# Queries by TensorE from transposed states, and the first half's decay on VectorE, in a recurrent block with experts

## What was changed

The states, keys and differences of a half lie interleaved (column, then group) instead of one group after the other. The decayed state of the first half is one product on VectorE, between the first half's delta and its outer product; ScalarE keeps the two pieces of the second half. The PQ product, its row sums and the broadcast of queries by DMA go. In their place, for every 4 steps, TensorE transposes four states into PSUM, ScalarE copies them to SBUF in two pieces, and TensorE multiplies each by a block matrix of queries (16 columns); ScalarE takes the wanted blocks out, 8 copies a tile. Gate products move to the odd slot of their step, behind the second outer product. Many background slots are renumbered.

```diff
-FIRST_GATE, GATE_EVERY = 44, 2
+FIRST_GATE, GATE_EVERY = 40, 2
...
-    return gate_at(p, e) - (1 if fast else 3)
+    return gate_at(p, e) - (1 if fast else 2)
...
 # TensorE
-                            if 2 * gate_at(p, e) == 2 * STEPS * k + slot:
+                            if 2 * gate_at(p, e) + 1 == 2 * STEPS * k + slot:
...
-                for c in range(part * N // parts, (part + 1) * N // parts):
-                    ins = pe.matmul(cell_ps[:, G * first:G * (first + steps)],
-                                    IDENT[:], PQ[:, first // HALF, c, first % HALF:first % HALF + steps, :],
-                                    start=(c == 0), stop=(c == N - 1))
+            def turn(j, b):
+                if j + b > 0:
+                    pe.wait_ge(turned_copied, 2 * (j * NBATCH + b))
+                pe.wait_ge(s_done, j * 2 * STEPS + 2 * BATCH * (b + 1) + 2)
+                for i in range(BATCH):
+                    ins = pe.transpose(turned_ps[:, P * i:P * i + P], SR[:, (b * BATCH + i) % RING, 2:130], IDENT[:])
+                ins.then_inc(turned, 1)
+            def ask(j, b):
...
+                pe.wait_ge(turned_copied, 2 * (j * NBATCH + b + 1))
+                for i in range(BATCH):
+                    t = b * BATCH + i
+                    ins = pe.matmul(asked_ps[:, 16 * (t % HALF):16 * (t % HALF) + 16], ST[:, b % 2, i, :],
+                                    QBLK[:, j % 2, t, :, :], start=True, stop=True)
+                ins.then_inc(asked, 1)
...
 # ScalarE
+            def turned_copy(j, b, half):
...
+                act.copy(ST[:, b % 2, 2 * half:2 * half + 2, :].rearrange("p i m -> p (i m)"),
+                         turned_ps[:, 256 * half:256 * half + 256]).then_inc(turned_copied, 1)
...
-                g = 2 * h + hh
-                ins = act.activation(QS[h][:, hh, :], SR[:, (t - 1) % RING, g, 0:N], ACT.Identity,
-                                     scale=beta[:, hh, h, t:t + 1])
+                ins = act.activation(QS[:, 1, :, hh], half_of(SR, (t - 1) % RING, 1).rearrange("p (j g) -> p g j", g=2)[:, hh, :], ACT.Identity,
+                                     scale=BN[j % 2][:, hh, 1, t:t + 1])
...
 # VectorE
-                for g in (2 * h, 2 * h + 1):
-                    ins = dve.tensor_tensor_reduce(PR[:, g, :], SR[:, (t - 1) % RING, g, :], KB[:, t, g, :], 1.0, 0.0,
-                                                   ALU.mult, ALU.add, DEL[:, g:g + 1])
+                for hh in range(2):
+                    g = 2 * h + hh
+                    ins = dve.tensor_tensor_reduce(PR[:, g, :], rows_of(SR, (t - 1) % RING, h)[:, hh, :], rows_of(KB, t, h)[:, hh, :],
+                                                   1.0, 0.0, ALU.mult, ALU.add, DEL[:, g:g + 1])
...
+            def decayed(j, t):
...
+                dve.tensor_tensor(QS[:, 0, :, :], half_of(SR, (t - 1) % RING, 0).rearrange("p (j g) -> p j g", g=2),
+                                  BN[j % 2][:, :, 0, t].unsqueeze(1).to_broadcast([P, N, 2]), ALU.mult).then_inc(decayed_done[0], 1)
...
-            def times_q(j, t):
...
-                dve.tensor_tensor(PQ[:, t // HALF, :, t % HALF, :].rearrange("p n g -> p g n"), SR[:, t % RING, :, 0:N], QB[:, t, :, :], ALU.mult).then_inc(pq_done, 1)
...
                     if there(j):
                         delta(j, t, 0)
                     background(k, 2 * t)
                     if there(j):
+                        decayed(j, t)
                         outer(j, t, 0)
                         delta(j, t, 1)
                         add(j, t, 0)
+                        outer(j, t, 1)
                     background(k, 2 * t + 1)
                     if there(j):
-                        outer(j, t, 1)
-                        if there(before[0]):
-                            times_q(*before)
                         add(j, t, 1)
```

More of the change, by code:

```diff
@@ L116, in route_slots, with turn_at, copies_at, ask_at @@
     return ROUTE_DVE, ROUTE_PE, ROUTE_ACT
[L119 to L125, removed]
+BATCH = 4
+NBATCH = STEPS // BATCH
+PER_HALF = NBATCH // 2
+def turn_at(b):
+    return 2 * (BATCH * b + BATCH + 1)
+def copies_at(b):
+    return 2 * (BATCH * b + BATCH + 3), 2 * (BATCH * b + BATCH + 5)
+def ask_at(b):
+    return 2 * (BATCH * b + BATCH + 7)
+TAKES = ((82, 84, 85, 86), (18, 20, 21, 22))
+CELL_SILU, CELL_PRODUCT, CELL_MATMUL, CELL_SUM = (88, 24), (95, 27), 28, 29
+SUMS_AFTER = 39
+INPUTS_DVE = (83, 84, 87, 91, 103, 107, 108, 111)
+INPUTS_PE = (92, 94, 98, 102)
+INPUTS_ACT = (93, 97, 101, 105, 109, 113, 117)
+QUERIES_PE, QUERIES_ACT = 112, (118, 121, 122, 125)
 PLACE_V = {2: ((1, 0), (1, 1))} | {STARTS[r] - 6 + 2 * b: ((r, b),) for r in range(2, NGRP) for b in range(B)}
 GD, GT, GA = 11, 3, 3
-PD, PP, PT, PA = 8, 2, 4, 8
+PD, PP, PT, PA = 8, 2, 4, 7
 def macaron_program(nc, x, w_in, w_k, w_v, w_q, w_beta, b_beta, w_out, cent, ebias, ws_up, ws_down, w_up, w_down,
-                    out, key_rows, query_rows):
+                    out, key_rows):
     with ExitStack() as ctx:
@@ L229, in macaron_program @@
         pd, pp, pt, pa = sem("pd"), sem("pp"), sem("pt"), sem("pa")
-        k_stored, q_stored, v_placed = (sem(s) for s in ("k_stored", "q_stored", "v_placed"))
+        k_stored, v_placed = sem("k_stored"), sem("v_placed")
         kb_in = [sem(f"kb_in{r}") for r in range(NGRP)]
[L232 to L238, removed]
+        query_blocks_cleared, queries_up, queries_placed = (sem(s) for s in (
+            "query_blocks_cleared", "queries_up", "queries_placed"))
+        delta_done, outer_done, u_done, s_done = (sem(s) for s in (
+            "delta_done", "outer_done", "u_done", "s_done"))
+        decayed_done = [sem("decayed_done0"), sem("decayed_done1")]
+        turned, turned_copied, asked, sq_taken = (sem(s) for s in ("turned", "turned_copied", "asked", "sq_taken"))
+        osilu_done, co_done, y_done, x2_done = (sem(s) for s in (
+            "osilu_done", "co_done", "y_done", "x2_done"))
+        mask_built = sem("mask_built")
         carried = sem("carried")
@@ L257, in us_of, with rows_of, half_of, absolute @@
             return us, slice(us[0], us[-1] + 1), slice(P * us[0], P * us[-1] + P)
-        def g_of(h):
-            return slice(2 * h, 2 * h + 2)
-        QS = [qs_ps[:, 0:2 * N].rearrange("p (g w) -> p g w", w=N), QS1[:]]
+        def rows_of(tile, i, h):
+            return tile[:, i, 66 * h:66 * h + 66].rearrange("p (j g) -> p g j", g=2)
+        def half_of(tile, i, h):
+            return tile[:, i, 2 + 64 * h:66 + 64 * h]
+        def absolute(j, slot):
+            return (j + 1) * 2 * STEPS + slot
         block = ctx.enter_context(nc.Block())
@@ L296, in iteration @@
                 if there(k):
[L298 to L305, removed]
+                    sp.wait_ge(pd, k * PD + 8)
@@ L306, in iteration @@
+                    for b in range(B):
+                        sp.dma_start(key_rows[:, :, 66 * b:66 * b + 66].rearrange("s t w -> t s w"),
+                                     KT[b * STEPS:(b + 1) * STEPS, :, 2 * b:2 * b + 66]).then_inc(k_stored, 16)
+                    sp.wait_ge(k_stored, 32 * (k + 1))
                     for r in range(NGRP):
                         if there(k - 1):
[L309 to L317, removed]
+                            sp.wait_ge(outer_done, (k - 1) * 2 * STEPS + 2 * STARTS[r + 1])
+                        steps = slice(STARTS[r], STARTS[r + 1])
+                        for s in range(4):
+                            sp.dma_start(KB[N * s:N * s + N, steps, :].rearrange("p t w -> p (t w)"),
+                                         key_rows[s, steps].rearrange("t w -> (t w)").partition_broadcast(N)).then_inc(kb_in[r], 16)
@@ L450, in cell_inputs, with queries @@
                     ins.then_inc(pt, 1)
[L452 to L459, removed]
-                for c in range(part * N // parts, (part + 1) * N // parts):
-                    ins = pe.matmul(cell_ps[:, G * first:G * (first + steps)],
-                                    IDENT[:], PQ[:, first // HALF, c, first % HALF:first % HALF + steps, :],
-                                    start=(c == 0), stop=(c == N - 1))
-                if part == parts - 1:
-                    ins.then_inc(sq_done if steps == HALF else third_quarter_summed, 1)
+            def queries(k):
+                pe.wait_ge(pd, (k + 1) * PD)
+                for c in range(4):
+                    ins = pe.matmul(kq_ps[:, P * c:P * c + P], WQ[:, c, :], XP[:], start=True, stop=True)
+                ins.then_inc(queries_up, 1)
+            def turn(j, b):
[6 more added lines that the diff above has]
+            def ask(j, b):
+                if b == 0:
+                    pe.wait_ge(queries_placed, G * (j + 1))
+                if b % PER_HALF == 0 and j + b > 0:
+                    pe.wait_ge(sq_taken, 4 * (2 * j + b // PER_HALF))
+                pe.wait_ge(turned_copied, 2 * (j * NBATCH + b + 1))
[4 more added lines that the diff above has]
+                ins.then_inc(asked, 1)
```

(116 more changed lines are left out.)

140 lines of the change are left out of this document (61 added, 79 removed).

## What the kernel has to compute

```python
x = x + 0.5 * ffn(layernorm(x))      # 64 experts, top 8, and a shared one
x = x + attn(layernorm(x))
x = x + 0.5 * ffn(layernorm(x))

# attn, batch 2, 1024 steps, 8 heads, state S of 32 x 32 per head
def step(S, inp):
    k, v, q, beta = inp
    kn = k / (jnp.linalg.norm(k, axis=-1, keepdims=True) + 1e-06)
    retrieved = jnp.einsum('bhij,bhj->bhi', S, kn)
    delta = v - retrieved
    S = jnp.tanh(beta[..., None] * S + delta[..., None] * kn[..., None, :])
    Sq = jnp.einsum('bhij,bhj->bhi', S, q)
    out = Sq * jax.nn.silu(Sq)
    return (S, out)
```

## The kernel as it stood

| what | value |
|---|---|
| time, median of 3 runs | 1635.13 us (1633.56 to 1635.73) |
| the profiled execution: its time, its span | 1634.09 us, 1632.3 us |
| VectorE (DVE) busy | 1542.7 us, 95% of the span |
| ScalarE (ACT) busy | 1522.7 us, 93% |
| TensorE matmul (PE) busy | 1166.0 us, 71% |
| chain that ended last | DVE 56%, ACT 25%, issue 13%, PE 5% |
| PQ products on VectorE | 1024, 375 ns each |
| decayed states on ScalarE | 4096, 281 to 308 ns each |
| HBM read, mean DMA rate | 142.41 MB, 92 GB/s |

### Profiler output for the unedited kernel

The page is one execution under the profiler, slowest core; times in us unless marked ns, Lnnn a source line. Parts: engine busy times, 40 slices in busy tenths (PEclk is TensorE's granted clock), DMA queues, the critical chain, the costliest instruction groups (busy, mean ns, idle before and its releaser), DMA issues.

```text
span 1632.3 us, 39678 instructions
## 1 busy us (share of the span) xinstructions
PE 1166.0 (71%) x7132; PEld 1011.1 (62%) x7132; DVE 1542.7 (95%) x14445; ACT 1522.7 (93%) x7187; POOL 49.5 (3%) x59
## 2 busy tenths in 40 slices
PE   6576667777667777667777766777776777766686
PEld 6475556666556666556666655666665666656576
DVE  4699999999999999999999999999999999999993
ACT  3699999999999999999999999999999999999992
POOL 0000000000000000000000000000000000000000
PEclk9577699999999999999999999999999999997797
DMA  5634519072450906336090632709154180824500
GB/s 129 140 78 92 128 27 193 5 160 58 95 127 16 206 4 150 68 77 144 10 207 10 134 85 57 165 5 194 28 111 107 36 186 4 175 44 103 119 2 5
DMA packets 84975, 150.32 MB, mean 92 GB/s; under 512 B 55088, under 2 KB 64240, under 8 KB 72432
## 3 DMA queue, kind: packets, MB, share of 16 engines
q1 hardware_dynamic: 84720, 147.77, 41.8%
HBM read 142.41 MB, written 5.31 MB: 90 GB/s over the span
## 4 chain that ended last, share of the span: by engine, by line
DVE 56%; ACT 25%; issue 13%; PE 5%; SPq 1%; DMA 0%; POOL 0%; DVEq 0%; POOLq 0%; ACTq 0%
DVE PR L847 14%; DVE UU L859 12%; DVE WT L853 10%; ACT QS L606 7%; ACT SR L613 7%; DVE HG L806 7%; ACT qs_ps L606 6%; DVE PQ L867 4%; DVE DEL L847 4%; ACT HS L537 2%; PE acc_ps L428 1%; DVE xn L702 1%; PE up L396 1%; PE up L403 1%; SPq L316 0%
## 5 line engine op out<-in xcount | busy, mean ns | idle before, releaser
L396 PE MATMUL up<-XT,WU 128*128 128x256 f32 (+1 forms) x1152 | 367.4, 403 | 394.2 <-DVE HG L806 388.7
L847 DVE CUSTOM_DVE_ANT_0 PR<-SR,KB 128x33 f32<-128x33 f32 x4096 | 619.5, 189 | 14.6 <-ACT KB L596 5.6
L606 ACT ACTIVATE qs_ps<-SR,BN 128x32 f32<-128x32 f32 x2048 | 574.9, 281 | 8.9
L613 ACT ACTIVATE SR<-UU 128x64 f32<-128x64 f32 x2048 | 513.8, 251 | 27.9 <-DVE UU L859 11.7
L606 ACT ACTIVATE QS<-SR,BN 128x32 f32<-128x32 f32 x2048 | 532.5, 308 | 0.0
L396 PEld LDWEIGHTS up<-XT,WU 128*128 128x128 f32 x1152 | 183.5, 200 | 474.3 <-DVE HG L806 467.7
L853 DVE TENSOR_TENSOR WT<-KB,DEL 128x64 f32<-128x64 f32 x2048 | 444.3, 217 | 6.7
L867 DVE TENSOR_TENSOR PQ<-SR,QB 128x128 f32<-128x128 f32 x1024 | 383.7, 375 | 0.6 <-ACT SR L613 0.3
L428 PE MATMUL acc_ps<-WD,HG 128*128 128x128 f32 x2048 | 341.5, 283 | 13.6 <-DVE HG L806 13.5
L428 PEld LDWEIGHTS acc_ps<-WD,HG 128*128 128x128 f32 x2048 | 317.5, 197 | 41.3 <-DVE HG L806 20.5
L847 DVE DVE_READ_ACCUMULATOR2_ANT DEL<- 128x1 f32 x4096 | 339.6, 83 | 1.4 <-issue 0.4
(11 more groups left out here) (96 smaller groups left out, 532.6 us busy)
## 6 DMA issues: line engine op xcount, KB each, us to landing
KB<-key_rows SPq DMA_DIRECT2D x192, 264.0 KB, 14.7
QB<-query_rows SPq DMA_DIRECT2D x192, 256.0 KB, 17.6
KB<-key_rows SPq DMA_DIRECT2D x64, 198.0 KB, 3.8
QB<-query_rows SPq DMA_DIRECT2D x64, 192.0 KB, 5.6
KB<-key_rows SPq DMA_DIRECT2D x64, 66.0 KB, 2.2
QB<-query_rows SPq DMA_DIRECT2D x64, 64.0 KB, 2.1
key_rows<-KT SPq DMA_DIRECT2D x64, 33.0 KB, 2.3
WU<-in_w_up SPq DMA_DIRECT2D x4, 512.0 KB, 6.8
```

Of the source, the lines that this page charges most:

```text
L396: ins = pe.matmul(to[:, cols], WU[:, e, :, :], XT[p % 2][:, both, :], start=True, stop=True)
L606: ins = act.activation(QS[h][:, hh, :], SR[:, (t - 1) % RING, g, 0:N], ACT.Identity, scale=beta[:, hh, h, t:t + 1])
L613: act.activation(SR[:, t % RING, g_of(h), 0:N], UU[:, g_of(h), :], ACT.Tanh).then_inc(s_done, 1)
L847: ins = dve.tensor_tensor_reduce(PR[:, g, :], SR[:, (t - 1) % RING, g, :], KB[:, t, g, :], 1.0, 0.0, ALU.mult, ALU.add, DEL[:, g:g + 1])
```

## Measured

New time over old: 1.0125, so slower.

| what | before | after |
|---|---|---|
| time, median of 4 runs | 1635.43 us | 1656.05 us (1653.67 to 1658.43) |
| ratio, after to before | | 1.0125 (95% interval 1.0113 to 1.0138) |
| profiled execution: time, span | 1634.09, 1632.3 us | 1656.54, 1654.7 us |
| VectorE busy | 1542.7 us (95%) | 1492.4 us (90%) |
| ScalarE busy | 1522.7 us (93%) | 1437.8 us (87%) |

The kernel became 1.25% slower although VectorE and ScalarE both have less to do. The steady stretch shows it too; this row of the windows view of the changed kernel answers to the earlier trace rows.

What follows compares the result with a forecast made beforehand. VectorE was taken to bound the steady stage: 0.08 us saved in a step without a gate and 0.07 with one, 77 us in 16 tiles, less some 10 given back, made 1568 us, range 1528 to 1622.

Steps and rivals of the forecast that it cites:

- VectorE bounds the steady stage, and the sum goes by its issue intervals: Steady tile of 96 us: VectorE busy 94.35, ScalarE 93.44, TensorE 69.31, so savings were summed from VectorE's issue intervals.
- Some 10 us are given back, for the first half's tanh and smaller background work: Some 10 us lost: the next step needs that tanh almost at once, and smaller background work no longer hides.
- ScalarE ends clearly below VectorE, so its added work costs nothing: ScalarE loses two of four decayed halves a step, gains half a transposed copy, ends clearly below VectorE; no time given.
- TensorE's new work is of similar load and off the path: TensorE swaps row sums for transposes and narrow products of similar load, off the path; no time given.
- The strongest way to the other side is slower stride-2 reads: Interleaved states slow four delta reductions by 0.03 us each, costing 123 us against 67, near 1690 us; slower overall 0.11.
- Gates behind the second outer product are no loss: In a gate step, 0.13 us lost behind the second outer product, 0.20 won ahead of the first; net 0.07 saved.

## Looking back

### Why the prediction was wrong

The main cause of the slower time is ScalarE's load in some twelve of each tile's 64 steps, with a late TensorE in three of them. The tanh that VectorE needs for its next delta stands there behind added copies or behind a copy that waits for TensorE, and VectorE stops: 77.6 us of such waits in the changed kernel, against 2.5 before. With four narrow copies made one, the placing of queries dropped for all but two tiles and TensorE's added work cut to a quarter, all in one kernel, the time was 1569.03 us against 1656.05; so these 87 us are what turned a gain of 66 into a loss of 21. (That kernel leaves out work that its answers need; it prices the waits and is no kernel to use.)

Point by point:

- *VectorE bounds the steady stage, and the sum goes by its issue intervals.* Right as far as it went. The forecast was that without PQ, the product with the query, the second subtraction saves only 0.10 us, because it then waits for its own outer product, and that a gate product in PQ's place costs 0.13 and frees 0.20 ahead of the first outer product. The rows gave 0.09, 0.11 and 0.21. The undisturbed steps fell by 0.06 us with a gate and 0.07 without (1.52 to 1.47, 1.33 to 1.27; forecast 0.07 and 0.08), some 63 us in all where the forecast had 77.
- *Some 10 us are given back, for the first half's tanh and smaller background work.* It looked at the wrong half. Over all steps the waits ahead of the first half's delta rose from 8.5 to 11.4 us, those ahead of the second half's from 8.7 to 93.6. That the kernel with ScalarE's and TensorE's added work cut lands within 1 us of the forecast 1568 is partly luck: the undisturbed steps gave some 63 us and not 77, and that kernel's TensorE does less than the change needs.
- *ScalarE ends clearly below VectorE, so its added work costs nothing.* This is the step that failed. It was reasoned on the mean of a tile: two decayed pieces fewer in each step, half a transposed copy more. The eight narrow copies and four placements of queries a tile weren't in it, and so were put at nothing. The mean did fall even with them, from 93.4 to 87.7 us in 96. But the pieces leave every step evenly, while the new work comes in lumps: eight copies of 32 partitions and four placements a tile, next to copies and silus already there. In step 11 a silu and a copy held the tanh back by 0.7 us, and ScalarE had 2.09 us of work where a step takes 1.47. One copy for four gave back 45.5 us, leaving out the placements 23.6.
- *TensorE's new work is of similar load and off the path.* Wrong in both halves. Its matmul busy time rose from 69.3 to 78.1 us in 96, and its lateness reached VectorE through ScalarE's queue. With three quarters of the added work left out, 24.8 us came back. Part of it was the clock: TensorE stood still for 1.06 us, in wait for the last narrow copy, in seven tiles the granted clock then fell from 1.00 to 0.50, and ScalarE waited 1.33 us for one result. With one copy in place of four the clock stayed at 1.00 there in tiles 3 to 14.
- *The strongest way to the other side is slower stride-2 reads.* It had no part in it: 188 ns a reduction against 189. The time did end on the other side, by a way that wasn't on the list.
- *Gates behind the second outer product are no loss.* Right for VectorE. Put back ahead of the first, beside the new decayed product, they lengthen an undisturbed step with a gate from 1.47 to 1.60 us, and the kernel took 1809.9 us, with TensorE's other work still numbered for the new place. But the new place had a price that the forecast put at nothing: the matmuls behind a late gate product stand ahead of a transpose that ScalarE waits for at step 22, 0.59 us a tile, some 9 us in all. With the gates put back nothing was lost there.

What isn't settled: moving the copies and placements to the end of their step, with all work kept, gave 1668.0 us, with the waits now ahead of the first half's delta; so it isn't only their place between the two tanhs that costs but ScalarE's load in those steps. Whether they could be spread over lighter steps wasn't tried. The Trainium skill ("Perfetto Trace Analysis", section "Identifying the Most-Contended Engine") judges ScalarE by its occupancy. Here occupancy alone doesn't show the loss: it fell from 93% to 87% while VectorE's waits for ScalarE's tanh rose from 2.5 to 77.6 us. And what makes the clock fall behind one pause and not behind the same pause in the next tile is open.

### What to carry to other kernels

When a tight loop runs across two engines, sum the second engine's work for each step and not for the whole tile: list what stands in its queue ahead of the result that the first engine needs, and compare that with the slack of that very step. Work taken evenly from all steps doesn't pay for work added to a few. And a copy that waits for a third engine, put into such a queue, puts that engine's lateness and its clock on the path.

### What the runs showed of the hardware

ScalarE's instructions overlapped their neighbours or not by the partition at which the two begin. The tanh, the silu and the wide copies begin at partition 0. The copies of 32 partitions that begin there too overlapped the instruction ahead and the one behind by about 0.1 us, as the wide ones do; those at partition 32, 64 or 96 began 0.02 us after the one ahead had ended, and the next one 0.02 after them. So a narrow copy cost 0.28 us in the queue, where the one at partition 0 cost 0.16. The placements did the same, 64 partitions each: from partition 0 they took 0.36 us to the next start, from partition 64 0.49. ScalarE's timeline in the changed kernel, at steps 60 and 62:

```profile
828.09 0.46 ACT L600 ACTIVATE QBLK<-kq_ps,MASK 64x256 f32<-64x256 f32 x1
828.45 0.25 ACT L651 ACTIVATE SR<-UU 128x64 f32<-128x64 f32 x1
...
829.38 0.35 ACT L588 COPY ST<-turned_ps 128x256 f32<-128x256 f32 x1
829.76 0.47 ACT L600 ACTIVATE QBLK<-kq_ps,MASK 64x256 f32<-64x256 f32 x1
830.25 0.26 ACT L651 ACTIVATE SR<-UU 128x64 f32<-128x64 f32 x1
```

The first, on partitions 0 to 63, overlaps the tanh behind it by 0.10 us; the second, on 64 to 127, starts 0.03 us after the copy ahead has ended, and the tanh starts 0.02 after it. This was the same for every such instruction in the steady tiles.

It isn't partition 64 itself that prevents the overlap. Ahead of the first tile the four placements stand one behind the other, two from partition 0 and two from partition 64. The timeline of two short windows, each of which touches one pair and joins it to one row (x2):

```profile
52.07 0.81 ACT L600 ACTIVATE QBLK<-kq_ps,MASK 64x256 f32<-64x256 f32 x2
```

```profile
52.91 0.83 ACT L600 ACTIVATE QBLK<-kq_ps,MASK 64x256 f32<-64x256 f32 x2
```

Each took 0.46 or 0.47 us, so within either pair they overlapped by 0.10 us; between the pairs lie 0.03 us. The group was the same in the changed kernel and in all six variants of it. So what goes with the lost overlap is a change of the starting partition from one instruction to the next. That is one group in each run, and no run was made to isolate it.
